# Channel attention's entry: the first batch's rows handled alone, its query parts sent by ScalarE's queue, the second half's parts sent when the first half's have landed

**Profiler page.** How to read it: one execution, slowest core, us unless ns; L and a number is a source line. 1 busy time by engine, 2 the same in 40 slices (tenths; PEclk the granted TensorE clock), 3 DMA queues, 4 the chain that set the end, 5 groups by cost and what they waited for, 6 DMA issues and landing times. The chain is left out here.

```text
span 2121.9 us, 27597 instructions
## 1 busy us (share of the span) xinstructions
PE 1902.4 (90%) x9636; PEld 1086.8 (51%) x9636; DVE 1175.1 (55%) x2295; ACT 967.1 (46%) x2065; POOL 629.8 (30%) x685
## 2 busy tenths in 40 slices
PE   4998889989968998999999999999989999968976
PEld 1444368654423663665357753477543666533444
DVE  6748447734447865873656626666310132457847
ACT  3775234423248655563536625266321222334766
POOL 6314355103417241340612212122213033214101
PEclk9999976989989999999999999999988999988998
DMA  8823300030010000101000000000022433253200
GB/s 153 142 77 113 104 23 23 2 155 0 0 40 1 1 1 1 60 1 60 1 1 1 1 1 0 0 1 1 1 102 109 152 141 120 77 162 112 69 1 21
DMA packets 46292, 107.74 MB, mean 51 GB/s; under 512 B 9628, under 2 KB 28841, under 8 KB 40998
## 3 DMA queue, kind: packets, MB, share of 16 engines
q1 hardware_dynamic: 43084, 97.11, 15.4%
q0 software_dynamic: 3072, 8.87, 1.3%
HBM read 75.30 MB, written 21.07 MB: 45 GB/s over the span
## 5 line engine op out<-in xcount | busy, mean ns | idle before, releaser
L2860 PEld LDWEIGHTS bank<-qa_cross_probs_t,qa_vx 128*128 128x128 f32 x1024 | 123.9, 191 | 84.8 <-ACT qa_cross_probs_t L2596 84.8
L2588 ACT ACTIVATE qa_cross_probs<-bank,qa_cross_neg_max 128x512 f32<-128x512 f32 x128 | 88.2, 689 | 156.1 <-DVE qa_cross_neg_max L2557 155.9
L2860 PE MATMUL bank<-qa_cross_probs_t,qa_vx 128*128 128x128 f32 x1024 | 145.5, 285 | 4.8 <-ACT qa_cross_probs_t L2596 4.8
L2557 DVE TENSOR_REDUCE qa_cross_neg_max<-bank 128x1 f32<-128x512 f32 x128 | 88.6, 692 | 96.5 <-PE bank L2854 92.9
L2854 PE MATMUL bank<-qa_kx,qa_qx 128*128 128x512 f32 x256 | 130.5, 594 | 3.7 <-PEq L49 3.7
L2674 POOL TENSOR_TENSOR qa_cross_shifted<-qa_cross_low,qa_cross_grid 128x512 f32<-128x512 bf16 x32 | 36.9, 1153 | 256.8 <-DVE qa_cross_grid L2667 256.8
L414 DVE TENSOR_REDUCE ca_neg_max<-bank 128x2 f32<-128x1024 f32 x64 | 77.6, 1222 | 30.1 <-PE bank L338 30.0
L2167 ACT ACTIVATE f_hid<-bank,f_b 128x320 f32<-128x320 f32 x64 | 33.7, 527 | 131.2 <-PE bank L2096 131.2
L414 DVE TENSOR_REDUCE ia_neg_max<-bank 128x2 f32<-128x1024 f32 x64 | 77.5, 1222 | 21.5 <-PE bank L338 21.5
L2107 PE MATMUL bank<-f_w,f_hid 128*128 128x256 f32 (+1 forms) x384 | 88.9, 384 | 0.5 <-ACT f_hid L2167 0.5
L2588 ACT ACTIVATE qa_self_probs<-bank,qa_self_neg_max 128x256 f32<-128x256 f32 x128 | 59.5, 470 | 56.3 <-DVE qa_self_neg_max L2557 56.3
(11 more groups left out here) (554 smaller groups left out, 4455.4 us busy)
## 6 DMA issues: line engine op xcount, KB each, us to landing
f_w<-in_f_w SPq DMA_DIRECT2D x21, 1024.0 KB, 7.1
ca_k<-ca_k_parts SPq DMA_DIRECT2D x48, 128.0 KB, 5.1
ia_k<-k_scratch SPq DMA_DIRECT2D x8, 768.0 KB, 7.3
f_w<-in_f_w SPq DMA_DIRECT2D x1, 3840.0 KB
ca_q<-ca_q_parts SPq DMA_DIRECT2D x48, 64.0 KB, 5.2
key_windows<-la_heads_t SPq DMA_DIRECT2D x12, 256.0 KB, 3.7
k_scratch<-f_w SPq DMA_DIRECT2D x4, 768.0 KB, 4.3
ia_q<-q_scratch SPq DMA_DIRECT2D x8, 384.0 KB, 5.4
```

Source lines behind the costliest of these rows:

```text
L2557: nc.vector.tensor_reduce(neg_max[:, i % 4, :], score_bank(i)[:].rearrange("p (s w) -> p s w", w=W), AX.X, ALU.max, negate=True).then_inc( ...
L2588: nc.scalar.activation(probs[:, i % 3, cols], score_bank(i)[:, cols], ACT.Exp, bias=neg_max[:, i % 4, s:s + 1], accum_out=sums[:, i % 4, s ...
L2860: last = nc.tensor.matmul(bank[:, kk * P:(kk + 1) * P], vx[:, b * KC + c, h // 2 * HD:(h // 2 + 1) * HD], probs_t[:, c, :], start=(c == 0) ...
```

**Timings so far.**

| what | us |
|---|---|
| time, median of 3 (lowest to highest) | 2098.78 (2098.59 to 2103.77) |
| time of the profiled execution | 2123.82 |
| its span | 2121.9 |
| TensorE busy in the span | 1902.4 (90%) |
| VectorE busy | 1175.1 (55%) |
| ScalarE busy | 967.1 (46%) |
| GpSimd busy | 629.8 (30%) |

**Reference program.**

```python
def _L0_xattn_ref(qkv, y):                     # y: 4 x 512 x 256
    q = qkv.reshape(bs * N_HEADS, ch, length)  # ch = 16, length = 256
    k = v = y.reshape(bs * N_HEADS, ch, -1)    # 512 keys
    scale = 1.0 / math.sqrt(math.sqrt(ch))
    weight = jnp.einsum('bct,bcs->bts', q * scale, k * scale)
    weight = jax.nn.softmax(weight, axis=-1)
    a = jnp.einsum('bts,bcs->bct', weight, v)
    return a.reshape(bs, -1, length)

x = x + _L0_xattn_ref(_layernorm(x, axis=-1), ctx_2048)
x = x + _L0_ffn_ref(_layernorm(x, axis=-1), ...)
...   # two more attention and feed-forward pairs
x = x + _L3_ffn_ref(...)
```

**Modification.** The rows are loaded in two transfers, first batch 0, then the keys of batch 0, then the other rows. VectorE and ScalarE measure and normalise the rows of batch 0 alone, carry out the first three split jobs (two of keys, one of queries, all of batch 0) and only then measure and normalise the rows of the other batches. ScalarE's queue issues the six query transfers of the first half, between its split steps. SyncE issues the six key transfers of the first half, then waits until all twelve of that half have landed, and then issues the second half as before. GpSimd clears the value tile without waiting for the rows.

```diff
@@ -74,10 +74,13 @@
 
 def load_rows(g, sp):
 
-    sp.dma_start(g.xn[:].rearrange("p c t -> p (c t)"), g.dram["x_rows"]).then_inc(g.rows_in, 16)
+    rows = g.xn[:].rearrange("p c t -> p (c t)")
     keys = g.ctx[:].rearrange("p c t -> p (c t)")
+    sp.dma_start(rows[:, 0:HALF], g.dram["x_rows"][:, 0:HALF]).then_inc(g.rows_in[0], 16)
     for b in range(B):
         sp.dma_start(keys[:, b * 2 * SK:(b + 1) * 2 * SK], g.dram["ctx_rows"][b]).then_inc(g.keys_in[b], 16)
+        if b == 0:
+            sp.dma_start(rows[:, HALF:], g.dram["x_rows"][:, HALF:]).then_inc(g.rows_in[1], 16)
 
 
 def setup(nc, g):
@@ -552,7 +555,7 @@
         def job(src, parts, a, ready):
             return src[:, a:a + HALF], [parts[:, r, a:a + HALF] for r in range(3)], ready
         keys = lambda act: act.wait_ge(self.g.keys_in[b], 16)
-        rows = lambda act: act.wait_ge(self.prep, 6 * B)
+        rows = lambda act: act.wait_ge(self.prep, 6 if b == 0 else 6 * B)
         return [job(self.k, self.k_parts, 2 * b * HALF, keys), job(self.k, self.k_parts, (2 * b + 1) * HALF, keys),
                 job(self.q, self.q_parts, b * HALF, rows)]
 
@@ -584,8 +587,7 @@
     def sync(self, sp):
         sp.wait_ge(self.splitter.third, 2)
         self.send_k(sp, 0)
-        sp.wait_ge(self.splitter.third, 3)
-        self.send_q(sp, 0)
+        sp.wait_ge(self.heads.half_in[0], self.heads.arrivals)
         self.send_k(sp, 1)
         self.send_q(sp, 1)
         self.load_values(sp, 0)
@@ -609,33 +611,54 @@
     def vector(self, dve):
         nc, steps = self.nc, Steps(dve, self.prep)
         row = lambda j: self.q[:, j * S:(j + 1) * S]
-        dve.wait_ge(self.g.rows_in, 16)
-        for j in range(2 * B):
-            steps.mark(nc.vector.bn_stats(self.stats[:, j, :], row(j)))
-        dve.wait_ge(self.prep, steps.count)
-        for j in range(2 * B):
-            steps.mark(nc.vector.bn_aggr(self.aggr[:, j, :], self.stats[:, j, :]))
-        dve.wait_ge(self.prep, steps.count)
-        self.splitter.subtract_step(dve, nc.vector, 0)
+        def measure(rows):
+            for j in rows:
+                steps.mark(nc.vector.bn_stats(self.stats[:, j, :], row(j)))
+            dve.wait_ge(self.prep, steps.count)
+            for j in rows:
+                steps.mark(nc.vector.bn_aggr(self.aggr[:, j, :], self.stats[:, j, :]))
+            dve.wait_ge(self.prep, steps.count)
+
+        def normalise(rows):
+            for j in rows:
+                steps.mark(nc.vector.tensor_scalar(row(j), row(j), self.aggr[:, j, 0:1], self.rstd[:, j:j + 1],
+                                                   ALU.subtract, ALU.mult))
+        first, later = range(2), range(2, 2 * B)
+        split = lambda i: self.splitter.subtract_step(dve, nc.vector, i)
+        dve.wait_ge(self.g.rows_in[0], 16)
+        measure(first)
+        split(0)
         dve.wait_ge(self.rs, 1)
-        for j in range(2 * B):
-            steps.mark(nc.vector.tensor_scalar(row(j), row(j), self.aggr[:, j, 0:1], self.rstd[:, j:j + 1],
-                                               ALU.subtract, ALU.mult))
-        for i in range(1, len(self.splitter.jobs) + 1):
-            self.splitter.subtract_step(dve, nc.vector, i)
+        normalise(first)
+        for i in range(1, 4):
+            split(i)
+        dve.wait_ge(self.g.rows_in[1], 16)
+        measure(later)
+        dve.wait_ge(self.rs, 2)
+        normalise(later)
+        for i in range(4, len(self.splitter.jobs) + 1):
+            split(i)
 
     def scalar(self, act):
         nc = self.nc
         nc.scalar.preload_act_table_set(LN_EXP_TABLE)
         self.splitter.scalar_step(act, 0)
-        act.wait_ge(self.prep, 4 * B)
-        nc.scalar.activation(self.rstd[:], self.aggr[:, :, 1], ACT.Ln, bias=self.g.eps[:, 0:1]).then_inc(self.act_steps, 1)
-        act.wait_ge(self.act_steps, 1)
-        nc.scalar.activation(self.rstd[:], self.rstd[:], ACT.Exp, scale=-0.5).then_inc(self.act_steps, 1)
-        act.wait_ge(self.act_steps, 2)
-
-        nc.scalar.mul(self.rstd[:], self.rstd[:], HR ** -0.5).then_inc(self.rs, 1)
-        for i in range(1, len(self.splitter.jobs) + 1):
+        def spread(rows, measured, steps):
+            act.wait_ge(self.prep, measured)
+            rstd = self.rstd[:, rows]
+            nc.scalar.activation(rstd, self.aggr[:, rows, 1], ACT.Ln, bias=self.g.eps[:, 0:1]).then_inc(self.act_steps, 1)
+            act.wait_ge(self.act_steps, steps + 1)
+            nc.scalar.activation(rstd, rstd, ACT.Exp, scale=-0.5).then_inc(self.act_steps, 1)
+            act.wait_ge(self.act_steps, steps + 2)
+
+            nc.scalar.mul(rstd, rstd, HR ** -0.5).then_inc(self.rs, 1)
+        spread(slice(0, 2), 4, 0)
+        for i in range(1, 4):
+            self.splitter.scalar_step(act, i)
+        act.wait_ge(self.splitter.third, 3)
+        self.send_q(nc.scalar, 0)
+        spread(slice(2, 2 * B), 6 + 4 * (B - 1), 2)
+        for i in range(4, len(self.splitter.jobs) + 1):
             self.splitter.scalar_step(act, i)
 
     def copy_values(self, pool, b):
@@ -644,7 +667,6 @@
 
     def gpsimd(self, pool):
         self.late_steps = Steps(pool, self.late_split)
-        pool.wait_ge(self.prep, 6 * B)
         self.nc.gpsimd.memset(self.v[:], 1.0).then_inc(self.v_cleared, 1)
         pool.wait_ge(self.v_cleared, 1)
 
@@ -3588,7 +3610,7 @@
         g.sent = nc.dram_tensor("sent_rows", (EXPERT_ROWS, D), F32).ap()
         g.made_rows = nc.dram_tensor("made_rows", (EXPERT_ROWS + 1, D), F32).ap()
         g.k_scratch = nc.dram_tensor("k_scratch", (B, STACK, HR * H * SK), BF16).ap()
-        g.rows_in = mem.sem("rows_in")
+        g.rows_in = [mem.sem("rows_in0"), mem.sem("rows_in1")]
         g.keys_in = [mem.sem(f"keys_in{b}") for b in range(B)]
         g.x_loaded_later = stages[0] == "a0"
         setup(nc, g)
```

**Predicted.** The chain and DMA-limited transfers before the first score (26.75 us) were taken to bound the entry, TensorE the rest. First score 5 us sooner, less 0.5 to 1 given back, leaves about 4.3 us: 2094.5 us, range 2088.5 to 2099.5.

**Effect.** The edit hardly moved the run time (+0.35%).

The changed kernel took 2110.59 us (median of 9 runs, 2106.64 to 2118.28), the kernel before 2103.77 us (9 runs, 2098.59 to 2106.65): a ratio of 1.0035, with a 95% interval of 1.0022 to 1.0047. It became slower, by about 7 us. The profiled executions (2118.28 us after, 2123.82 before) are single runs, so only positions inside the first block are compared in them.

What follows compares the result with a forecast made beforehand.

Steps and rivals of the forecast that it cites:

- a quarter of its 2.68 us: Chain before the first score: three quarters of the normalising (2.0 us) come off it, of 2.68 us for all eight row tiles.
- The failed step: Entry chain of the first block: the first key issue moves from 15.0 to about 10 us.
- The forecast's own terms for this step: Before the first key issue: 2.0 us of statistics and 2.0 of normalising removed, batch 0's rows and keys 1.5 to 2 sooner.
- From the first issue to the first score, 11.75 us as before: First half's transfers: limited by the DMA engines, still 11.75 us, so first score at about 21.5 us, 5 us sooner.
- the queue of ScalarE gives little: First half's queries: no longer wait 3.8 us behind the key issues, but little gain as the DMA engines are the limit.
- The second half lands 11 us after the first score: Second half's keys: issued at the first score, landing 11 us after it instead of 9.5, a partly hidden 1.5 us wait.
- a price to subtract from the gain: Later second half: 0.5 to 1 us given back from the 5 us gained at the first score.
- A gain at the entry stays to the end: After the entry: TensorE is the limit, the loop and later blocks start earlier as a whole, and the gain stays.
- the 4.3 us that were forecast: Whole kernel: net gain of about 4.3 us, 0.2%, from 5 us less 0.5 to 1.
- The strongest way to the other side: Following groups: maxima pushed behind key transfers, waits like the 3.29 us twice more, 5 us lost and 2 more, about 2101 us.
- The level: Whole kernel's absolute time: predicted 2094.5 us, range 2088.5 to 2099.5 us.
- the sign of the change: Whole kernel: faster by over 0.3% with chance 0.27, within 0.3% with 0.67, slower by over 0.3% with 0.06.

**Why the prediction was wrong.**

**The main cause.** The kernel became slower because two normalising instructions of VectorE ran for 11.86 us beside GpSimd's clears of two tiles, where two such instructions with no clear beside them take 0.73 us. The prediction priced the first batch's normalising at a quarter of its 2.68 us and didn't mention the one line of the diff that let GpSimd start its clears (6.92 us each) at 4.94 us instead of after the rows were normalised. In the kernel before, with that line alone taken away, the kernel took 2111.43 us against 2103.55, 1.0052 times (1.0021 to 1.0083); so that line suffices for a loss of this size. With the line left as the change has it, and only the first batch normalised by another form of instruction (`scalar_tensor_tensor`), the changed kernel took 2099.23 us: the loss was gone.

**The failed step.** The prediction said that the first key issue would come at about 10 us instead of 15.0. It came at 21.45. Where the first batch's normalising was kept free of the clears, it came at 10.28 us (GpSimd clearing after that batch) and at 10.56 us (the batch normalised by `scalar_tensor_tensor`): the forecast of about 10 us was right without the clears, and the missing term is 11 us. The forecast's own terms for this step (2.0 us of statistics, 2.0 of normalising, 1.5 to 2 of earlier rows) add up to 5.5 to 6 and so to 9 to 9.5 us; the rows came only 1.31 us earlier, and VectorE then waited 1.17 us for the first cast of the keys.

**From the first issue to the first score, 11.75 us as before.** Right. The changed kernel shows 33.17 - 21.45 = 11.72 us, and the two variants just named 11.64 and 11.67. The prediction said that the queue of ScalarE gives little, since the DMA engines are the limit. That fits: in the changed kernel the last query was issued 5.80 us after the first key issue (22.66 + 4.59 - 21.45) instead of 7.76 before (18.97 + 3.79 - 15.00), and the first score came no sooner after it. A run with this queue alone changed was not made.

**The second half lands 11 us after the first score.** Right: 44.48 - 33.17 = 11.31 us, with 2.08 us of waiting on TensorE (1.5 forecast). But it wasn't a price to subtract from the gain. When the second half was sent without waiting for the first to land, the first score came 13.01 us after the first key issue instead of 11.72, TensorE waited twice for the maxima's rows (1.75 and 3.26 us) instead of once (2.28 us), and the next block began at 160.75 us instead of 158.50. In this pair of traces the hold gave about 2 us; the times (2110.82 against 2110.59 us) don't tell the two kernels apart.

**A gain at the entry stays to the end.** Right with a condition that was missed. VectorE works on the other batches' rows before it takes the first maximum, so an early first score is worth only what VectorE can follow. With the clears moved behind the first batch, the first score came 4.83 us earlier than before the change, but VectorE took the first maximum 4.81 us after it, the next block began 1.16 us earlier, and the kernel took 2102.17 us against 2103.55 (ratio 1.0010, 0.9974 to 1.0046). With the first batch normalised by the other form, VectorE followed 1.59 us after the score, and the kernel took 2099.23 us, a ratio of 0.9970 (0.9936 to 1.0005). The next block began 3.91 us earlier, near the 4.3 us that were forecast for the change as made. The median of the times is 4.3 us lower as well, but the interval reaches from 13 us lower to 1 us higher, so the equality of the two numbers proves nothing.

**The strongest way to the other side** was said to be maxima that come late behind the key transfers, with a wait like the 3.29 us of before twice more. That isn't what happened: there was one such wait, and it shrank from 3.29 to 2.28 us.

**The level.** The forecast counted from 2098.78 us, the median of three runs, where nine runs of the kernel before gave 2103.77. That put it some 5 us too low besides; even so the sign of the change was wrong.

**Why the two engines exclude each other.** The rows show that a `tensor_scalar` begun during a clear ends just after that clear (4849 and 7090 ns against 406 ns), while a `tensor_tensor` in the same stretch keeps its 0.69 us; in the kernel before with GpSimd's wait alone taken away, eight `bn_stats` took 2.71 us beside a clear, as they did without one. The Trainium skill, "SBUF — State Buffer", section "Who interferes with whom", says that VectorE and GpSimd share a pair of ports that one of them holds for a whole instruction, that `tensor_scalar` can enter a mode that needs the pair, and that `tensor_tensor` contends only with a GpSimd instruction that reads; the clears only write. The trace agrees in what each form did beside a clear: `tensor_scalar` was held until its end and `tensor_tensor` was not slowed. It does not show the mode: with no clear beside them eight `tensor_scalar` took 2.68 us and eight `bn_stats` on the same rows 2.71, so the form that was held ran no faster than one that was not. That the ports are what `tensor_scalar` waits for was not shown by a run here; that it waits for the clear, and that another form doesn't, was.

**What to carry to other kernels.**

A wait that no data asks for may be keeping two engines apart: before taking it away, look at what the released engine will run beside, instruction form by instruction form. Price a stage by the rows of the engine that runs it and by what will run on the other engines at its new place, not by its old duration alone. And where an entry is made earlier, follow each in-order engine up to its first instruction of the loop: the last to arrive sets what the gain is worth.

**What was not expected of the hardware.**

- One instruction of VectorE on 128 x 256 float32 elements lasted 4849 or 7090 ns instead of 406 ns, and counted as busy all that time: the profile names no waiting, so the stall shows only as a mean duration far off that of the same group elsewhere.
- Back-to-back clears let little through. With the second clear beginning 0.06 us after the first ended, one normalising instruction finished at that seam (7.16 us + 4849 ns, 0.15 us after the first clear's end) and the next waited for the whole second clear.
- `scalar_tensor_tensor` with a broadcast operand gave the same normalisation beside a clear at 0.88 us for two, against 11.86 us for two by `tensor_scalar` beside the clears, and 0.73 us with no clear beside them.
